# Mean and variance products of an attention layer and an expert layer as two rounded passes each

### Which function is being tuned?

```python
# linear attention, 8 heads; LayerNorm of every token over 128 numbers x 8 heads
kv  = cumsum(einsum('blah,bldh->bladh', k, v), axis=1)
qkv = einsum('blah,bladh->bldh', q, kv)
den = einsum('blah,blah->blh', q, cumsum(k, axis=1))
y = x[..., None] + layer_norm(qkv / den, axes=(-2, -1))
out = relu(relu(y.reshape(B, L, D * H) @ w1 + b1) @ w2 + b2) + x
# expert layer on the LayerNorm of its input: 8 experts, the best two weighted per token
acc += ((up + 1) * quick_gelu(gate)) @ Wd * w_e + bd * w_e     # for each expert e
```

### What was edited?

In attention the head sum is split into a rounded part (copied by ScalarE) and a remainder (subtracted by GpSimd), and the mean and variance products become two rounded passes each, placed four and two heads later in the MLP product; the mean goes to another bank. VectorE's subtraction of the mean moves behind the query clip and the products for the denominators. Three `head_inputs` run ahead of `mlp1_end`. In the expert layer the centring and variance products are split in the same way, and the bias product becomes one rounded pass over 24 rows, with weights and bias split on them; ScalarE's work on expert 1 moves ahead of its change of function tables.

```diff
                     if e:
-                        at_least(pool, s["mean"], c)
-                        over_heads(6 * c, s["z_out"], 8 * c + 6, 8 * c + 8, zs1).then_inc(s["zsum"], 1)
+                        over_heads(6 * c, s["z_out"], 8 * c + 6, 8 * c + 8, sum1).then_inc(s["zsum"], 1)
+                        pool.wait_ge(s["zs_hi"], c + 1)
                         at_least(pool, s["var"], c)
-                        over_heads(6 * c + 3, s["zz"], 2 * c + 1, 2 * c + 2, vs1).then_inc(s["vsum"], 1)
+                        low(sum_lo, sum1, sum_hi).then_inc(s["zs_lo"], 1)
+                    if e:
+                        pool.wait_ge(s["zs_lo"], c + 1)
+                        over_heads(6 * c + 3, s["zz"], 2 * c + 1, 2 * c + 2, sum1).then_inc(s["vsum"], 1)
+                        pool.wait_ge(s["vs_hi"], c + 1)
+                        pool.wait_ge(s["mean"], c + 1)
+                        low(sum_lo, sum1, sum_hi).then_inc(s["vs_lo"], 1)
...
+                def both_parts(out, const, low, high):
+                    mm(out, const[:, :], low, start=True, stop=False)
+                    return mm(out, const[:, :], high, start=False, stop=True)
...
                     if e:
                         pe.wait_ge(s["z_out"], 8 * c + 8)
-                        mlp1(1, range(0, 2))
-                        pe.wait_ge(s["zsum"], c + 1)
-                        mm(bank[4][:, 0:PAIR], core.meanh, zs1[:, :], start=True, stop=True).then_inc(s["mean"], 1)
-                        mlp1(1, range(2, HEADS))
+                        mlp1(1, range(0, 6))
+                        pe.wait_ge(s["const_r"], CONSTS)
+                        pe.wait_ge(s["zs_lo"], c + 1)
+                        if a:
+                            pe.wait_ge(s["exp"], 4 * n + 1)
+                        else:
+                            at_least(pe, s["rz"], c)
+                        both_parts(bank[0][:, 0:PAIR], meanh_r, sum_lo[:, :], sum_hi[:, :]).then_inc(s["mean"], 1)
+                        mlp1(1, range(6, HEADS))
...
                         scores(0)
                     if e:
+                        mlp1(2)
                         pe.wait_ge(s["zc"], 2 * c + 2)
-                        mlp1(2)
                     if a:
                         for half in range(2):
                             pe.wait_ge(s["qc"], 2 * n + half + 1)
...
                         if a:
                             pe.wait_ge(s["lnd"], 2 * n + 2)
-                        pe.wait_ge(s["vsum"], c + 1)
-                        mm(bank[1][:, 0:PAIR], core.meanh, vs1[:, :], start=True, stop=True).then_inc(s["var"], 1)
-                        mlp1(3, range(4, HEADS)).then_inc(s["m"], 1)
+                        mlp1(3, range(4, 6))
+                        pe.wait_ge(s["vs_lo"], c + 1)
+                        both_parts(bank[1][:, 0:PAIR], meanh_r, sum_lo[:, :], sum_hi[:, :]).then_inc(s["var"], 1)
+                        mlp1(3, range(6, HEADS)).then_inc(s["m"], 1)
...
                     if b:
                         head_inputs(1 - par, 0)
+                        head_inputs(1 - par, 1)
+                        if e:
+                            pe.wait_ge(s["lnz"], c + 1)
+                        head_inputs(1 - par, 2)
                     if e:
                         pe.wait_ge(s["xs_lo"], c + 1)
                         for f in range(4):
                             mlp1_end(f)
                     if b:
-                        for i in range(1, 6):
-                            if e and i >= 3:
+                        for i in range(3, 6):
+                            if e:
                                 pe.wait_ge(s["hid"], 4 * c + i - 2)
                             head_inputs(1 - par, i)
...
+                    if e:
+                        act.wait_ge(s["zsum"], c + 1)
+                        at_least(act, s["var"], c)
+                        nc.scalar.copy(sum_hi[:, :], sum1[:, :]).then_inc(s["zs_hi"], 1)
+                    if a:
...
                     if e:
+                        act.wait_ge(s["vsum"], c + 1)
+                        act.wait_ge(s["mean"], c + 1)
+                        nc.scalar.copy(sum_hi[:, :], sum1[:, :]).then_inc(s["vs_hi"], 1)
                         act.wait_ge(s["var"], c + 1)
                         f(lnz[:, :], bank[1][:, 0:PAIR], ACT.Ln, bias=core.eps).then_inc(s["lnz"], 1)
...
-                    if e:
-                        dve.wait_ge(s["mean"], c + 1)
-                        for i in range(2):
-                            x = z[:, :].rearrange("p (a b c n) -> p b a c n", a=2, b=2, c=2)[:, i]
-                            for half in range(2):
-                                y = x[:, half]
-                                last = tt(y, y, over(bank[4][:, 0:PAIR], 2), ALU.subtract)
-                            last.then_inc(s["zc"], 1)
                     if a:
...
                             tt(ksum[:, nx], q[:, nx], ksum[:, nx], ALU.mult).then_inc(s["qc"], 1)
+                    if e:
+                        dve.wait_ge(s["mean"], c + 1)
+                        for i in range(2):
+                            x = z[:, :].rearrange("p (a b c n) -> p b a c n", a=2, b=2, c=2)[:, i]
+                            for half in range(2):
+                                y = x[:, half]
+                                last = tt(y, y, over(bank[0][:, 0:PAIR], 2), ALU.subtract)
+                            last.then_inc(s["zc"], 1)
...
+                    pool.wait_ge(s["h_hi"], j + 1)
+                    at_least(pool, s["ch"], j)
+                    nc.gpsimd.tensor_tensor(h_lo[:, :], hT[:, bass.ds(j * CHUNK, CHUNK)], h_hi[:, :].bitcast(F32), ALU.subtract
+                                            ).then_inc(s["h_lo"], 1)
+                    pool.wait_ge(s["sq_hi"], j + 1)
+                    at_least(pool, s["ssq"], j)
+                    nc.gpsimd.tensor_tensor(sq_lo[:, :], square[:, :], sq_hi[:, :].bitcast(F32), ALU.subtract
+                                            ).then_inc(s["sq_lo"], 1)
...
-                    mm(bank[7][:, 0:CHUNK], down_b[:, :], tokwT[:, :], start=True, stop=False)
+                    mm(bank[7][:, 0:CHUNK], bias3[:, :], w3T[:, :], start=True, stop=False)
...
                 def step(j, par, a=True, b=True, c=True):
                     i, bpar, m = j - 1, 1 - par, j - 2
-                    if a:
-                        at_least(pe, s["xn"], j)
-                        mm(bank[6][:, 0:CHUNK], core.center, hT[:, bass.ds(j * CHUNK, CHUNK)],
-                           start=True, stop=True).then_inc(s["ch"], 1)
                     if b:
                         pe.wait_ge(s["x_lo"], i + 1)
                         up(i, bpar, 0)
                     if a:
-                        pe.wait_ge(s["sq"], j + 1)
+                        pe.wait_ge(s["const_r"], 2)
+                        pe.wait_ge(s["h_lo"], j + 1)
+                        at_least(pe, s["xn"], j)
+                        mm(bank[6][:, 0:CHUNK], ones_c[:, :], h_lo[:, :], start=True, stop=False)
+                        mm(bank[6][:, 0:CHUNK], ones_c[:, :], h_hi[:, :], start=False, stop=True).then_inc(s["ch"], 1)
+                    if b:
+                        up(i, bpar, 1)
+                        down(i, 0)
+                    if a:
+                        pe.wait_ge(s["sq_lo"], j + 1)
                         at_least(pe, s["tokwT"], j - 1)
                         at_least(pe, s["gap"], j)
-                        mm(bank[7][:, 0:CHUNK], core.mean, square[:, :], start=True, stop=True).then_inc(s["ssq"], 1)
-                    if b:
-                        up(i, bpar, 1)
-                        down(i, 0)
+                        mm(bank[7][:, 0:CHUNK], ones_m[:, :], sq_lo[:, :], start=True, stop=False)
+                        mm(bank[7][:, 0:CHUNK], ones_m[:, :], sq_hi[:, :], start=False, stop=True).then_inc(s["ssq"], 1)
+                    if b:
+                        up(i, bpar, 2)
+                        down(i, 1)
                     if c:
                         if a:
                             pe.wait_ge(s["lnv"], j + 1)
+                        else:
+                            pe.wait_ge(s["b3"], 1)
                         finish(m)
                     if b:
-                        for e in range(2, 4):
-                            up(i, bpar, e)
-                            down(i, e - 1)
+                        up(i, bpar, 3)
+                        down(i, 2)
                     if c:
                         pe.wait_ge(s["out"], m + 1)
...
                     if a:
-                        act.wait_ge(s["ch"], j + 1)
-                        at_least(act, s["ssq"], j)
-                        f(square[:, :], bank[6][:, 0:CHUNK], ACT.Square).then_inc(s["sq"], 1)
+                        at_least(act, s["ch"], j)
+                        at_least(act, s["h_lo"], j)
```

(94 more changed lines are left out.)

### What does the profiler show before the change?

How to read it: one execution, slowest core, us unless ns; L and a number is a source line. 1 busy time by engine, 2 the same in 40 slices (tenths; PEclk the granted TensorE clock), 3 DMA queues, 4 the chain that set the end, 5 groups by cost and what they waited for, 6 DMA issues and landing times. The chain is left out here.

```text
span 3084.2 us, 53151 instructions
## 1 busy us (share of the span) xinstructions
PE 2733.7 (89%) x15668; PEld 2330.4 (76%) x15668; DVE 2196.5 (71%) x6912; ACT 1857.6 (60%) x3970; POOL 712.1 (23%) x936
## 2 busy tenths in 40 slices
PE   8789999999999998999999999988886767676766
PEld 6578888888888887899999999956654555555555
DVE  4366676676676673666666666684669999999997
ACT  1255655555555553444444444376577998999986
POOL 0033443443443343000000000003202232322221
PEclk9899999999999999999999999998997888888878
DMA  8423322322322321100000000000000000000000
GB/s 325 129 70 75 77 63 73 77 65 71 77 66 69 77 69 31 64 1 0 0 0 0 0 0 0 0 1 0 0 0 1 4 9 6 8 6 8 6 9 14
DMA packets 100367, 119.54 MB, mean 39 GB/s; under 512 B 18521, under 2 KB 93537, under 8 KB 100002
## 3 DMA queue, kind: packets, MB, share of 16 engines
q1 hardware_dynamic: 99826, 117.36, 13.8%
q10 hardware_dynamic: 432, 0.99, 0.1%
HBM read 38.06 MB, written 4.72 MB: 14 GB/s over the span
## 5 line engine op out<-in xcount | busy, mean ns | idle before, releaser
L1035 ACT ACTIVATE moe_gel<-banks,moe_up_b 128x384 f32<-128x384 f32 x384 | 220.7, 581 | 362.2 <-PE banks L953 361.9
L1093 DVE SCALAR_TENSOR_TENSOR moe_hid<-banks,moe_up_b,moe_gel 128x384 f32<-128x384 f32 x384 | 234.9, 617 | 208.2 <-ACT moe_gel L1035 207.6
L560 PE MATMUL banks<-att_u_hi,att_m_lo 128*128 128x288 f32 x1024 | 331.5, 324 | 2.7 <-DVE att_z L827 1.3
L561 PE MATMUL banks<-att_u_hi,att_m_hi 128*128 128x288 f32 x1024 | 302.0, 295 | 0.0
L562 PE MATMUL banks<-att_u_lo,att_m_hi 128*128 128x288 f32 x1024 | 301.1, 294 | 0.0
L963 PE MATMUL banks<-moe_w_down,moe_hid 128*128 128x128 f32 x2304 | 290.2, 276 | 1.2
L963 PEld LDWEIGHTS banks<-moe_w_down,moe_hid 128*128 128x128 f32 x2304 | 282.4, 191 | 5.7 <-issue 5.0
L951 PE MATMUL banks<-moe_x_hi,moe_w_lo 128*128 128x384 f32 x768 | 281.6, 367 | 0.6 <-DVE moe_hid L1093 0.6
L953 PE MATMUL banks<-moe_x_hi,moe_w_hi 128*128 128x384 f32 x768 | 258.6, 337 | 0.0
L952 PE MATMUL banks<-moe_x_lo,moe_w_hi 128*128 128x384 f32 x768 | 258.6, 337 | 0.0
L509 POOL TENSOR_TENSOR att_zs<-att_z 128x576 f32<-128x576 f32 x128 | 201.5, 1597 | 191.4 <-ACT att_z L725 126.6
(11 more groups left out here) (345 smaller groups left out, 7333.8 us busy)
## 6 DMA issues: line engine op xcount, KB each, us to landing
x<-in_x SPq DMA_DIRECT2D x32, 858.0 KB, 4.6
att_kk<-att_k_hi SPq DMA_DIRECT2D x256, 72.0 KB, 2.1
att_kk<-att_k_lo SPq DMA_DIRECT2D x256, 72.0 KB, 2.1
att_qq<-att_q_hi SPq DMA_DIRECT2D x256, 72.0 KB, 2.1
att_qq<-att_q_lo SPq DMA_DIRECT2D x256, 72.0 KB, 2.1
out_tokens<-pat_final SPq DMA_DIRECT2D x24, 192.0 KB, 2.0
fold_w<-in_att_w SPq DMA_DIRECT2D x1, 2048.0 KB, 17.9
moe_w_up<-in_moe_up SPq DMA_DIRECT2D x8, 256.0 KB, 6.6
```

What stands on the lines that cost most here:

```text
L560: mm(out, w["m_lo"][:, m], u_hi[:, of_head(h)], start=h == 0, stop=False)
L561: mm(out, w["m_hi"][:, m], u_hi[:, of_head(h)], start=False, stop=False)
L1035: f(gel[c][:, :], bank[2 * c][:, 0:CHUNK], ACT.Gelu_apprx_sigmoid, bias=up_b[:, 4 * e + c:4 * e + c + 1]).then_inc(s["gelu"], 1)
L1093: v.scalar_tensor_tensor(out=hid[e % 2][:, c * CHUNK:(c + 1) * CHUNK], in0=bank[2 * c + 1][:, 0:CHUNK], scalar=up_b1[:, m:m + 1], in1=gel[ ...
```

### What were the times without the change?

| what | value |
|---|---|
| median of three runs | 3084.78 us |
| the profiled execution, its own time / its span | 3086.09 us / 3084.2 us |
| busy in the span: PE, DVE, ACT, POOL | 2733.7, 2196.5, 1857.6, 712.1 us |
| attention stage, about 200 to 1230 us; expert stage, about 1300 to 2030 us | granted TensorE clock 1.00 in both |
| TensorE busy between 1400 and 1600 us (expert stage) | 199.56 of 200 us |
| between 600 and 1400 us, TensorE's weight load of the mean product (L621) waited for GpSimd | 6.4 us in 19 waits |
| one attention cycle: key sums (L819) on DVE | from 817.31 us, 1.90 us |
| the same cycle: query clip (L831), query times key sums (L836) on DVE | 0.45 us, 3.19 us for two |
| the same cycle: GpSimd's adding over heads (L509) of the squares | began at 821.80 us |

### What happened to the run time?

Change in run time: +0.88%.

| | median us | runs |
|---|---|---|
| before, same session | 3084.48 (3083.1 to 3084.93) | 4 |
| changed | 3112.18 (3110.51 to 3113.67) | 4 |

The ratio is 1.0088, with a 95% interval of 1.0075 to 1.0100: slower by 27.7 us. The profiled execution of the changed kernel took 3113.36 us, with a span of 3111.6 us and a mean granted clock of 0.933 (before: 0.940).

A forecast was written before the change was run, and what follows sets the result against it. TensorE was taken to bound both attention and the expert layer, so work leaving its stream shortens the kernel unless a new wait takes it back: 3084.8 - 29 (expert layer) - 3 (attention) = 3053 us, range 3030 to 3077 us.

The forecast's parts named there:

- The layers behind the expert layer: Stages after the expert layer: the forecast sum has no term for them, only 29 us and 3 us for the two changed stages.
- The balance of attention: Attention: 0.45 us saved a cycle against a remaining wait; 0.1 us slower to 0.3 us faster a cycle, 3 us saved in all.
- a wait of some 0.8 us: Attention, TensorE at the variance product: wait left each cycle after the copy, the remainder and the later mean.
- partly paid by the wait for xs_lo: Attention: the wait for xs_lo goes as three head_inputs step ahead, offsetting part of the 0.8 us wait; no separate size given.
- The delay of the variance: Attention: the mean's subtraction starts about 1.7 us later behind query clip and products; variance's sum ends near 829.3, not 827.59 us.
- The expert layer: Expert layer: cheaper centring, variance and bias products save 1.4 us a chunk, 33 us for 24 chunks, less 4 us; net 29 us.
- The other side: Attention: wait for the variance is 2 us a cycle, attention loses 40 us, kernel ends near 3095 us; slower given 0.08.

### Why was the prediction wrong?

The prediction was 3053 us, 32 us faster; measured were 3112.18 us, 27.7 us slower (ratio 1.0088, 1.0075 to 1.0100). The causes of the outcome, by size: one repeated selection in the untouched pattern layer cost 24 us; in attention TensorE waits for the remainder of a sum (the part that rounding leaves), which lengthened that stage by 21 us, and its first pair took another 3 us, for a reason that was not found; the expert layer gave back 24 us of it, less 3 us at its start.

- **The layers behind the expert layer.** The prediction's sum holds only attention and the expert layer, and so takes the rest as unchanged. This unspoken step failed. The pattern layer has a branch that depends on the data: a tile whose shortlist did not suffice is selected again in full. The new rounding changed the values a little, and one tile fell on the other side. With one such repeat forced in the kernel before, that kernel took 3107.67 us in place of 3086.12, and its pattern layer 767.0 us in place of 742.9; in the changed kernel it took 767.2. Five traces without a repeat lie between 739.4 and 743.3 us, so its cost is 24 to 28 us. With the branch switched off in the changed kernel, it took 3090.32 us. The change of the expert layer alone brings the repeat, that of attention alone does not. Which of the expert layer's three rounded products does it was not tried. This loss hangs on the values of these inputs and not on the schedule; other inputs were not tried.

- **The balance of attention.** The prediction saw 0.45 us a cycle saved, "a wait of some 0.8 us" left and "partly paid by the wait for xs_lo", and took the stage as 3 us faster. This step failed in two terms. By its own sum the cycle is 0.35 us slower, unless the vanished wait for `xs_lo` (the remainder of the last term of the MLP product) pays more than that in every cycle; but TensorE's wait for it amounted to 1.6 us in 3 waits in the whole stage before the change, so there was nothing to pay with. And the wait was under-sized. The full variance product had cost 0.48 us a cycle beyond the passes around it, and two rounded passes cost 0.26 us where nothing holds them; but with its wait the rounded variance product cost 1.48 us, so the wait is 1.2 us. The mean product went from 0.72 to 0.56 us: only 0.16 us saved, because both kernels had a wait there. The cycle went from 33.22 to 33.80 us, which is 15.8 us up to the last scores, and the end of the stage, with no other pair to fill the gaps, took another 5.2 us. The first pair, at the start, took 3 us more, a term that the prediction did not have and that stays open. The change in attention alone took 3109.53 us, 23.4 us over before.

- **The delay of the variance.** The prediction had the subtraction of the mean start "about 1.7 us later" because it stands behind the query work. It does start 1.8 us later, counted from the first pass of the second MLP product (4.18 us after it, before 2.38), but the order is not the cause: in the cycles shown the subtraction starts 1.21 us after the start of the mean product (before 1.23). It is later because the mean product is later, by four heads. With the old order put back in the attention change, the kernel took the same time (ratio to before 1.0079, against 1.0081). The order only chooses which wait is paid: in the new one VectorE's two products for the denominators take 0.83 us in place of 3.19 us, as GpSimd isn't adding then; with the old one put back they took 3.16 us, and TensorE waited 0.8 us a cycle for them instead of for the variance.

- **What does cost.** The remainder of the variance's sum puts a copy on ScalarE and a subtraction on GpSimd behind the sum, 1.86 us up to the product, for a saving on TensorE of 0.2 us. With the variance alone back as a full product, and the mean and all the rest of attention's change kept, the variance product went from 1.28 to 0.48 us a cycle, attention's stage from 1038.0 to 1012.0 us and the kernel to 3075.94 us, 0.30% faster than before (0.9970, 0.9957 to 0.9982). What is left of attention's change then (the rounded mean, VectorE's new order, the earlier `head_inputs`) makes the stage 7.8 us shorter than before; how that splits between them was not tried. The rounded variance cost more than all this won.

- **The expert layer.** The prediction had 1.4 us a chunk, 33 us in all, less 4 us at the start. The mechanism held, the size was too large: a step went from 32.03 to 31.09 us, 0.94 us, and the layer from 769.6 to 745.2 us; its start took 3.4 us more. Two terms were mis-sized. The 0.73 us of the variance product held a wait for VectorE's hidden result, which moved behind the centring product and stayed: the two products together saved 0.2 us a step (the centring product from 0.83 to 0.90 us, the variance product from 0.90 to 0.61 us, each up to the second pass behind it), where the prediction had 0.76 us. And the bias product saved 0.47 us, not 0.63; the products behind it gave another 0.2 us that was not predicted.

- **The other side.** The prediction named a wait of 2 us a cycle for the variance. It was a wait in this place, of 1.2 us. Attention lost 24 us in all, not the 40 us named; what carried the kernel past the 3095 us named was the stage that the prediction did not look at.

### What carries over to other kernels?

Splitting an operand into a rounded part and a remainder is cheap where the operand is ready early, and dear where it is the last link of a chain: compare what the split adds to the chain (here 1.86 us) with the work that the bounding engine has between the product that starts the chain and the one that ends it, and not with the cost of the product (0.2 us saved). If a product at the head of a chain is moved back by four units of filler and the one at its end by two, two units of cover are lost. And when a change alters rounding, look in the later stages for branches that depend on data, and count their executions in both traces before any of their time is put down to the change itself.

### What did the runs show of the hardware?

- VectorE's multiplication of two fp32 operands of 128x288 in on-chip memory takes 0.45 us alone and about 1.6 us while GpSimd adds (median 456 ns over 64 in the changed kernel, 1586 ns before, 1581 ns with VectorE's old order put back). "SBUF — State Buffer" of the Trainium skill, section "SBUF: two separate sides", says that the pair of ports which VectorE and GpSimd share is "an exclusive lock, not a bandwidth split", held for the whole instruction; the traces agree, as 60 of the 64 products in each of the two slow cases end 0.3 us after the end of a GpSimd addition of 1.6 to 1.7 us.
- A taken branch on VectorE is dear. Of the 27.4 us from the reduction ahead of the branch to the memset behind it in the changed kernel, some 14 us are instructions' time. The engine stood 5.5 us before the first instruction of the repeat and 3.1 us behind the last one (3.0 and 5.8 us in the forced repeat), in waits for nothing that the profile shows, and another 0.6 us (0.4 us) in each round. With the expert layer's change alone the two waits were 5.5 and 3.1 us. In all three traces the longer of the two, and only that one, has one 8 KB transfer of instructions in it (DMA queue q14, at 2573.03, 2588.60 and 2550.85 us), which ends 1.2 to 1.5 us before VectorE goes on; whether the extra 2.5 us are the wait for it was not tried, nor what the other 3 us are.
- In the expert layer a switch between fp32 and rounded passes costs little: the rounded pass behind six short fp32 products starts 0.26 us before its successor, in place of 0.17 us.
